# Three small copies between the scan's segments handed from VectorE to GpSimd

### What is the reference?

```python
xn = _layernorm(x, ln_w, ln_b)
a = gamma * jnp.tanh(jnp.einsum('btd,nd->btn', xn, Wa_w) + Wa_b)
a_hat = jnp.fft.fft(a, axis=-1)
mag = jnp.maximum(jnp.abs(a_hat), 1e-08)
a_hat = a_hat * jax.nn.sigmoid(2.0 * (1.0 - mag))
u_hat = jnp.fft.fft(jnp.einsum('btd,nd->btn', xn, WB_w) + WB_b, axis=-1)
_, h_hat = jax.lax.associative_scan(combine, (a_hat, u_hat), axis=1)  # (a1*a2, a2*b1 + b2)
h = jnp.real(jnp.fft.ifft(h_hat, axis=-1)).astype(x.dtype)
y = jnp.einsum('btn,dn->btd', h, WC_w) + WC_b + D_skip * residual
...
x = x + _layernorm(y)
x = x + _layernorm(ffn(_layernorm(x)))      # 8 experts, top 2, clipped SwiGLU
```

### What was edited?

GpSimd makes three of the four copies: the end of quarter 2 into `ends`, and the two rows of `carry` for quarters 1 and 2. Its first copy waits for a semaphore that the scan's last two operations raise (`scan_done`), its third for one that the two operations behind `after` raise (`after_done`). VectorE waits for `ends_set` before its second round and for `carry_set` before `G`. The points `ends_end` and `carry_end`, at which TensorE's idle matmuls are released, are now behind VectorE's one copy and behind its second round.

```diff
+            pool.wait_ge(fills, 5)
+            pool.wait_ge(b1l_done, 2)
+            pool.wait_ge(scan_done, 2)
+            pool.tensor_copy(ends[:, 1, :], K[quad(2), 0:4, C]).then_inc(ends_set, 1)
+            pool.wait_ge(ends_set, 1)
+            pool.tensor_copy(carry[quad(1), :], K[quad(0), 0:2, C]).then_inc(carry_set, 1)
+            pool.wait_ge(carry_set, 1)
+            pool.wait_ge(after_done, 2)
+            pool.tensor_copy(carry[quad(2), :], after[:, 0, :]).then_inc(carry_set, 1)
...
-                loose(dve.tensor_tensor(E[:, 2:4, d:], q1[:, 2:4, 0:n], q2[:, 2:4, 0:n], ALU.add))
-                settle(chain[0] - 1)
-                loose(dve.tensor_tensor(E[:, 0:2, d:], q1[:, 0:2, 0:n], q2[:, 0:2, 0:n], ALU.add))
+                states = dve.tensor_tensor(E[:, 2:4, d:], q1[:, 2:4, 0:n], q2[:, 2:4, 0:n], ALU.add)
                 if 2 * d < C:
...
+                else:
+                    states.then_inc(scan_done, 1)
+                    settle()
+                    dve.tensor_tensor(E[:, 0:2, d:], q1[:, 0:2, 0:n], q2[:, 0:2, 0:n], ALU.add).then_inc(scan_done, 1)
                 d *= 2
-            settle()
...
-            for q in (1, 2):
-                loose(dve.tensor_copy(ends[:, q - 1, :], K[quad(q), 0:4, C]))
-            loose(dve.tensor_copy(carry[quad(1), :], K[quad(0), 0:2, C]))
+            dve.wait_ge(scan_done, 2)
+
+            link(dve.tensor_copy(ends[:, 0, :], K[quad(1), 0:4, C]))
             ends_end = chain[0]
-            settle(chain[0] - 1)
             old = K[quad(0), 0:2, C]
             for q in (1, 2):
+                if q == 2:
+                    dve.wait_ge(ends_set, 1)
...
                 if q == 1:
-                    loose(dve.tensor_copy(carry[quad(2), :], new))
+                    real.then_inc(after_done, 1)
+                    imaginary.then_inc(after_done, 1)
+                    dve.wait_ge(after_done, 2)
...
                 old = new
-
+            dve.wait_ge(carry_set, 2)
```

More of the change, by code:

```diff
@@ L213, in build @@
         mix_done = sem("mix_done")
+        scan_done = sem("scan_done")
+        after_done = sem("after_done")
+        ends_set = sem("ends_set")
+        carry_set = sem("carry_set")
         nb_done = sem("nb_done")
@@ L298, in pair_cols, with quad @@
             return slice(i * PT * P, (i + 1) * PT * P)
+        def quad(q):
+            return slice(q * NS, (q + 1) * NS)
         near_end = ends_end = carry_end = None
@@ L626, in _ @@
                 settle(chain[0] - 1)
-                loose(dve.tensor_tensor(E[:, 2:4, d:], q1[:, 2:4, 0:n], q2[:, 2:4, 0:n], ALU.add))
-                settle(chain[0] - 1)
-                loose(dve.tensor_tensor(E[:, 0:2, d:], q1[:, 0:2, 0:n], q2[:, 0:2, 0:n], ALU.add))
+                states = dve.tensor_tensor(E[:, 2:4, d:], q1[:, 2:4, 0:n], q2[:, 2:4, 0:n], ALU.add)
                 if 2 * d < C:
+                    loose(states)
+                    settle(chain[0] - 1)
+                    loose(dve.tensor_tensor(E[:, 0:2, d:], q1[:, 0:2, 0:n], q2[:, 0:2, 0:n], ALU.add))
                     settle(chain[0] - 1)
                     negate(d)
+                else:
+                    states.then_inc(scan_done, 1)
+                    settle()
+                    dve.tensor_tensor(E[:, 0:2, d:], q1[:, 0:2, 0:n], q2[:, 0:2, 0:n], ALU.add).then_inc(scan_done, 1)
                 d *= 2
-            settle()
-            def quad(q):
-                return slice(q * NS, (q + 1) * NS)
-            for q in (1, 2):
-                loose(dve.tensor_copy(ends[:, q - 1, :], K[quad(q), 0:4, C]))
-            loose(dve.tensor_copy(carry[quad(1), :], K[quad(0), 0:2, C]))
+            dve.wait_ge(scan_done, 2)
+            link(dve.tensor_copy(ends[:, 0, :], K[quad(1), 0:4, C]))
             ends_end = chain[0]
-            settle(chain[0] - 1)
             old = K[quad(0), 0:2, C]
             for q in (1, 2):
+                if q == 2:
+                    dve.wait_ge(ends_set, 1)
                 end, part_ = ends[:, q - 1, :], after[:, q - 1, :]
@@ L650, in _ @@
                 link(dve.scalar_tensor_tensor(part_, old, end[:, 2:3], end[:, 0:2], ALU.mult, ALU.add))
[L651 to L655, removed]
-                if q == 1:
-                    loose(dve.tensor_copy(carry[quad(2), :], new))
+                real = dve.scalar_tensor_tensor(new[:, 0:1], old[:, 1:2], end[:, 3:4], part_[:, 0:1],
+                                                ALU.mult, ALU.subtract, reverse1=True)
+                imaginary = dve.scalar_tensor_tensor(new[:, 1:2], old[:, 0:1], end[:, 3:4], part_[:, 1:2],
+                                                     ALU.mult, ALU.add)
+                if q == 1:
+                    real.then_inc(after_done, 1)
+                    imaginary.then_inc(after_done, 1)
+                    dve.wait_ge(after_done, 2)
+                else:
+                    loose(real)
+                    loose(imaginary)
+                    settle()
                 old = new
+            dve.wait_ge(carry_set, 2)
             carry_end = chain[0]
```

### Where does the old version spend its time?

One profiled execution on the slowest core, in us unless ns is written; L12 is line 12 of the kernel. 1 busy time (PEld: TensorE's weight loads), 2 busy tenths in 40 slices (PEclk: granted clock), 3 DMA queues, 4 the chain that ended last, 5 costly groups with the idle time before them and its releaser, 6 DMA issues.

```text
span 76.3 us, 1299 instructions; the slowest of 8 cores (75.4 to 76.3 us)
## 1 busy us (share of the span) xinstructions
PE 65.9 (86%) x424; PEld 47.4 (62%) x426; DVE 59.6 (78%) x230; ACT 42.8 (56%) x75; POOL 11.8 (15%) x25
## 2 busy tenths in 40 slices
PE   3997698798663999899999999999999999999600
PEld 1332463635121634498888876878889999999500
DVE  4087398999989699490999999853998997899960
ACT  6107789946794022679699999489995000030130
POOL 3039600000000166200650000000000000030150
PEclk9999999999999659999999999999999999999999
DMA  0888999995000000000000000000000000000202
GB/s 0 221 135 162 165 294 314 376 398 173 20 0 0 0 0 0 0 0 4 9 0 0 0 0 0 0 0 0 4 0 0 0 9 0 0 0 2 67 0 69
DMA packets 2406, 4.62 MB, mean 61 GB/s; under 512 B 216, under 2 KB 1504, under 8 KB 2272
## 3 DMA queue, kind: packets, MB, share of 16 engines
q1 hardware_dynamic: 2400, 4.54, 21.2%
HBM read 4.28 MB, written 0.26 MB: 60 GB/s over the span
## 4 chain that ended last, share of the span: by engine, by line
PE 62%; DVE 21%; ACT 4%; DMA 4%; issue 3%; POOL 2%; POOLq 1%
PE bank L1002 18%; PE bank L978 11%; PE bank L983 10%; PE bank L979 10%; DMA XL<-in_x 4%; PE bank L859 4%; PE bank L927 3%; ACT L410 2%; PE bank L937 1%; PE bank L1052 1%; DVE q L618 1%; DVE q L620 1%; DVE st L505 1%; PE bank L1036 1%; DVE p L586 1%
## 5 line engine op out<-in xcount | busy, mean ns | idle before, releaser
L859 PE MATMUL bank<-idle 128*128 128x512 bf16 x46 | 13.1, 435 | 2.4 <-DVE idle L532 1.2
L1002 PEld LDWEIGHTS bank<-w_s,lin 128*128 128x128 f32 x128 | 14.4, 192 | 0.1
L1002 PE MATMUL bank<-w_s,lin 128*128 128x128 f32 x128 | 14.5, 275 | 0.0
L978 PE MATMUL bank<-tT_hi,w_hi 128*128 128x512 f32 (+1 forms) x34 | 13.3, 393 | 0.3 <-ACT tT_hi L450 0.3
L979 PE MATMUL bank<-tT_hi,w_lo 128*128 128x512 f32 (+1 forms) x34 | 12.9, 382 | 0.0
L983 PE MATMUL bank<-tT_lo,w_hi 128*128 128x512 f32 (+1 forms) x34 | 12.7, 383 | 0.0
L467 ACT ACTIVATE glu<-bank,b1g 128x512 f32<-128x512 f32 x16 | 10.9, 689 | 2.4 <-PE bank L983 2.3
L859 PEld LDWEIGHTS bank<-idle 128*128 128x128 bf16 x48 | 4.8, 110 | 10.6 <-issue 3.8
L461 ACT ACTIVATE lin<-bank,b1l 128x512 f32<-128x512 f32 x16 | 10.9, 689 | 0.2
L781 DVE SCALAR_TENSOR_TENSOR acc<-bank,wts,acc 128x128 f32<-128x128 f32 x32 | 9.9, 346 | 1.1
L766 DVE SCALAR_TENSOR_TENSOR lin<-glu,lin 128x1024 f32<-128x1024 f32 (+1 forms) x9 | 9.9, 1105 | 0.8
(11 more groups left out here) (139 smaller groups left out, 83.9 us busy)
## 6 DMA issues: line engine op xcount, KB each, us to landing
w_s<-in_w SPq DMA_DIRECT2D x4, 512.0 KB, 11.0
w_s<-in_w SPq DMA_DIRECT2D x1, 1024.0 KB, 14.7
third_s<-in_third SPq DMA_DIRECT2D x1, 364.0 KB, 6.4
XL<-in_x SPq DMA_DIRECT2D x1, 256.0 KB, 3.2
X<-in_x SPq DMA_DIRECT2D x1, 256.0 KB, 13.8
second_s<-in_second SPq DMA_DIRECT2D x1, 128.0 KB, 4.4
out<-fin SPq DMA_DIRECT2D x1, 128.0 KB, 1.9
out<-fin SPq DMA_DIRECT2D x2, 64.0 KB, 1.5
```

What stands on the lines that cost most here:

```text
L859: pe.matmul(bank[:, to, :], idle[:, 0:P], idle[:], start=True, stop=True)
L978: pe.matmul(dst, w1_hi[:, e, c], tT_hi[:, t], start=True, stop=False)
L1002: return pe.matmul(to, hid[:, e, h, j * P:(j + 1) * P], w2_s[:, e, h * D:(h + 1) * D], start=(h == 0), stop=(h == HB - 1))
```

### How long did it take before?

| what | value |
|---|---|
| time, median of 3 (lowest to highest) | 77.88 us (77.85 to 78.14) |
| the profiled execution | time 78.07 us, span 76.3 us on core 4 |
| busy: PE, DVE, ACT, POOL | 86%, 78%, 56%, 15% of the span |
| chain that ended last, by engine | PE 62%, DVE 21%, ACT 4%, DMA 4% |
| spans of the cores, 0 to 7 | 75.8, 75.8, 76.1, 76.0, 76.3, 76.0, 75.7, 75.4 us |
| granted TensorE clock, 0 to 7 | 0.991, 0.990, 0.978, 0.992, 0.978, 0.977, 0.991, 0.988 |
| clock from 27 to 28 us | 0.50 on cores 2, 4 and 5, 1.00 on the others |
| TensorE's own stops on core 1 between 20.4 and 24.6 us | 0.75, 0.39 and 1.17 us |
| first operation on `H` (DVE), core 1 and core 4 | starts at 24.13 and 24.16 us |
| first matmul of the experts, core 1 and core 4 | starts at 31.64 and 32.18 us |

### Did it help?

Faster: a run takes 0.7% less time than it did.

| | before | after |
|---|---|---|
| time, median (lowest to highest) | 78.03 us (77.85 to 78.14), 6 executions | 77.50 us (77.30 to 77.62), 6 executions |
| ratio to before | 1 | 0.993, 95% interval 0.9913 to 0.9947 |
| profiled execution: time, span of the slowest core | 78.07, 76.3 us | 77.54, 75.8 us |
| spans of the cores, 0 to 7, us | 75.8, 75.8, 76.1, 76.0, 76.3, 76.0, 75.7, 75.4 | 75.3, 74.9, 75.5, 74.9, 75.5, 75.5, 75.8, 75.3 |

The kernel is 0.7% faster, 0.55 us of 78.03. Six more lines of the page of after answer to the page of before; the slowest core is now core 6.

What follows compares the result with a forecast made beforehand. The prediction took VectorE's sequence from the scan to `H` to bound the kernel there, TensorE the experts to the end. Slots of 0.37 + 0.19 = 0.56 us made 77.88 - 0.55 = 77.3 us, between 76.8 and 77.6.

Steps and rivals of the forecast that it cites:

- The path: From the scan to `H`, VectorE's sequence bounds the kernel; a copy taken out of it is worth its whole slot.
- The size of a slot: VectorE's copies each take about 0.19 us until the next start; 0.37 + 0.19 = 0.56 us come off the path.
- The extra waits: VectorE's added waits for GpSimd cost a few hundredths of a us at most where they are met already.
- GpSimd in time: GpSimd's first copy is done at about 20.9 us, wanted at 21.4; its third at 21.75, wanted at 22.0.
- The way to a slower kernel: GpSimd's copies across partitions take about 1 us each; `G` starts near 23.6, kernel ends near 78.9 us; chance of slower 0.05.
- The clock: TensorE's first two stops shrink; no core falling gains the slowest up to another 0.5 us; one of eight likelier still falls.
- The base: The kernel's time before the change, 77.88 us, from which 0.55 us was taken to give 77.3 us.

### Why was the prediction right?

The main cause of the outcome: VectorE's sequence between scan and `G` is shorter by three copy slots of 0.19 us. From the first copy to `G` it took 2.00 or 2.01 us on every core before and 1.42 or 1.43 us after, and everything behind it kept its length (7.51 or 7.52 us from `H` to the experts on a core at full clock, 44.1 to 44.2 us from there to the end). The time fell by 0.55 us, 0.7%.

- The path. The prediction held that this sequence bounds the kernel there and that a slot out of it is worth its full length. Right: with the third copy alone moved the stretch was 1.81 us and the kernel 0.16 us faster, with the first two alone 1.62 us and 0.31 us, with all three 1.43 us and 0.55 us.
- The size of a slot. It was read as 0.19 us from start to start, not as the 0.16 us for which a copy is busy, and summed to 0.56 us. The traces give 0.57 us. The extra waits, allowed a few hundredths, cost nothing that shows.
- GpSimd in time. The prediction put the end of GpSimd's first copy at about 20.9 us and of its third at 21.75, wanted at 21.4 and 22.0. The trace of core 6 has 20.89 and 21.66, wanted at 21.39 and 22.01. Its wrong number here hardly showed: the handover from VectorE to GpSimd, taken as 0.08 us from another pair of operations, took 0.16 us ahead of the first copy (20.55 to 20.71) and 0.13 us ahead of the third (21.35 to 21.48). A copy took 0.18 us where 0.20 was assumed, from a multiplication. The margin of 0.35 us swallowed both.
- The way to a slower kernel, copies of about 1 us each on GpSimd because they cross partitions, did not happen: 0.178 us for each of the three, which all cross partitions, beside VectorE's 0.158. The Trainium skill, in "GPSIMD Engine Reference", section "4.1 Engine selection", says of operations with one input that GpSimd runs them roughly at the line rate. No run here shows a rate: the copies have 2 or 4 elements per partition, and both sizes took 0.178 us.
- The shared access. VectorE's operations with two inputs took as long beside GpSimd's copies as without them: the first operation of the first round, which both of GpSimd's early copies overlap, took 0.208 us before and after. The Trainium skill, in "GPSIMD Engine Reference", section "1. Specifications", names contention between the two engines when VectorE has two inputs in SBUF; at this size no run here shows any.
- The clock. A fall is a drop of a core's granted clock to its lower level, 1.2 GHz, near 25 us; it costs that core 0.50 to 0.55 us. The prediction expected TensorE's first two stops to shrink to about 0.4 and 0.15 us and one of eight cores to fall still, and so put no gain from the clock into its sum. The stops are 0.36 and 0.20 us (0.39 less one slot of 0.19), and 5 of 48 cores fell, one in each of five executions of six. The up to 0.5 us that it allowed for no falls at all was the price of one core and too much for the kernel, as the measured gains show. Four more idle matmuls in TensorE's third stop took all falls away. They gave the kernel before 0.10 us (interval -0.07 to 0.27) and left VectorE's stretch at 2.00 us; they gave the changed kernel 0.25 us. With them in both, the change was still worth 0.70 us. So the gain of the change is not the clock's.
- The base. The predicted 77.3 us was 0.2 us below the measured 77.5. The step of 0.55 us was right; it was taken from 77.88 us, the median of three executions, while six gave 78.03. The base was the term that was off.

### What carries over to other kernels?

Where one engine's small operations follow each other in the chain of waits, price one by the distance from its start to the next start (0.19 us here for a copy that is busy for 0.16), and see which of them the next operation does not read: those can go to an idle engine. Then put two times beside each other for each one moved, when the other engine is done and when the result is wanted; here 0.35 us of margin were left over a handover of 0.13 to 0.16 us. By the same numbers a copy whose result the next operation wants at once would not have paid: handover and copy (0.16 + 0.18 us) are longer than the slot. That is worked out, no run tried it.

### What did the runs show that was not expected?

- Ahead of its first copy GpSimd started 0.16 or 0.17 us behind the end of the VectorE operation that released it, and 0.12 or 0.13 us ahead of the third, which followed its second copy after 0.35 us. Where the third copy was GpSimd's only one, after 12 us without work, the same handover took 0.16 or 0.17 us. Ahead of its power operations it started 0.08 us behind (26.41 to 26.49 before), after 17 us without work. VectorE's own next operation started 0.02 to 0.03 us behind. Why copy and power differ was not tried.
- The cores of one chip differ in the start of this stretch, by 1.2 us in one profile (20.15 to 21.34 us) and by 0.4 to 0.7 us in the others, and the time is that of the slowest. So a fall of the clock that costs its core 0.5 us often costs the kernel nothing: of 29 executions of the kernel before, 28 had a fallen core, but in only 15 was the slowest core one of them, and in one more it tied. Taking all falls away from that kernel gained 0.10 us by the ratio, against an expected 0.2 to 0.3; the interval still reaches 0.27. In the changed kernel the fallen core was the slowest in 4 of 6 executions, and the same four idle matmuls took another 0.25 us off by the ratios (0.9930 to 0.9897), from only four executions.
- The short middle stop (0.20 for 0.39 us) went with fewer fallen cores, 19 of 136 against 86 of 320 in the two kernels with 0.39 us, although the long stop of 1.17 us behind it was the same. The first stop (0.36 for 0.75 us) shows no such effect: 33 of 136 against 72 of 320. This is a count, not an experiment on its cause.
